# Summing two key tiles instead of four per denominator group in the last units of a shared-key attention

### What is the reference?

```python
nx = _rmsnorm(X, g1)
Q = (nx @ Wq.T).reshape(B, S, H, dk).transpose(0, 2, 1, 3)      # H = 4, dk = 32
Kc = nx @ Wkc.T
Vc = nx @ Wvc.T
scores = jnp.einsum('bhsd,btd->bhst', Q, Kc) * scale
attn = jax.nn.softmax(scores, axis=-1)
out = jnp.einsum('bhst,btd->bhsd', attn, Vc)
```

### Which lines change?

In the last two units of each batch (`u >= UNITS - SHORT`) GpSimd adds two key tiles per total: seven totals of one add each instead of four totals with ten adds. TensorE gets a group of denominator matmuls for each total, and these stand at the second pair of tiles behind the total's last one. The other twelve units keep the totals of four. The counts that the engines wait for come from tables of prefix sums.

```diff
--- before.py
+++ after.py
@@ -757,9 +757,12 @@
 UQ = 256
 UT = UQ // P
 SUMS = 3
-QUADS_OF_TILES = 3
-ADDS = 3 * QUADS_OF_TILES + 1
-SUMS_PER_UNIT = QUADS_OF_TILES + 1
+FOURS = [(0, 4), (4, 8), (8, 12), (12, 14)]
+TWINS = [(i, i + 2) for i in range(0, KT - 2, 2)]
+SHORT = 2
+SUMMED = [TWINS if u >= UNITS - SHORT else FOURS for u in range(UNITS)] * 2
+SUMS_BEFORE = [sum(len(x) for x in SUMMED[:U]) for U in range(2 * UNITS + 1)]
+ADDS_BEFORE = [sum(b - a - 1 for x in SUMMED[:U] for a, b in x) for U in range(2 * UNITS + 1)]
 GRP = 4
 
 
@@ -834,7 +837,8 @@
 
         def sums_with(T):
 
-            return T // KT * ADDS + min(3 * (T % KT // 4) + max(T % 4, 1), ADDS)
+            U, i = divmod(T, KT)
+            return min(ADDS_BEFORE[U] + sum(min(b - 1, max(i, a + 1)) - a for a, b in SUMMED[U] if a <= i), ADDS_BEFORE[U + 1])
 
         def block_of(U):
             return U % UNITS
@@ -1086,20 +1090,21 @@
 
                 for U in range(BATCH * UNITS):
                     between(U)
-                    for j in range(SUMS_PER_UNIT):
-                        T, n = U * KT + 4 * j, U * SUMS_PER_UNIT + j
+                    adds = ADDS_BEFORE[U]
+                    for j, (a, b) in enumerate(SUMMED[U]):
+                        T, n = U * KT + a, SUMS_BEFORE[U] + j
                         total = psum[:, n % SUMS, :, :]
                         pool.wait_ge(exp_done, T + 2)
                         if n >= SUMS:
                             pool.wait_ge(den_mm, n - SUMS + 1)
                         nc.gpsimd.tensor_tensor(total, pt[:, T % RING, :, :], pt[:, (T + 1) % RING, :, :],
                                                 ALU.add).then_inc(summed, 1)
-                        if j < QUADS_OF_TILES:
-                            for i in (2, 3):
-                                pool.wait_ge(exp_done, T + i + 1)
-                                pool.wait_ge(summed, U * ADDS + 3 * j + i - 1)
-                                nc.gpsimd.tensor_tensor(total, total, pt[:, (T + i) % RING, :, :],
-                                                        ALU.add).then_inc(summed, 1)
+                        for i in range(2, b - a):
+                            pool.wait_ge(exp_done, T + i + 1)
+                            pool.wait_ge(summed, adds + i - 1)
+                            nc.gpsimd.tensor_tensor(total, total, pt[:, (T + i) % RING, :, :],
+                                                    ALU.add).then_inc(summed, 1)
+                        adds += b - a - 1
 
             @block.tensor
             def _(pe):
@@ -1195,8 +1200,8 @@
                     last.then_inc(pv_mm, 1)
 
                 def sums(U, j):
-                    n = U * SUMS_PER_UNIT + j
-                    pe.wait_ge(summed, U * ADDS + min(3 * j + 3, ADDS))
+                    n = SUMS_BEFORE[U] + j
+                    pe.wait_ge(summed, ADDS_BEFORE[U] + sum(b - a - 1 for a, b in SUMMED[U][:j + 1]))
                     for h in range(HB):
                         last = nc.tensor.matmul(pvb[h * DK:(h + 1) * DK, UQ:2 * UQ], ones[:, :], psum[:, n % SUMS, h, :],
                                                 start=False, stop=False, skip_group_check=True)
@@ -1213,7 +1218,7 @@
                 def close(U):
                     values(U, KT - 2)
                     values(U, KT - 1)
-                    sums(U, SUMS_PER_UNIT - 1)
+                    sums(U, len(SUMMED[U]) - 1)
                     last_sums(U)
 
                 def post(U):
@@ -1257,8 +1262,9 @@
                             if gi > 0:
                                 values(U, 2 * gi - 2)
                                 values(U, 2 * gi - 1)
-                            if gi >= 3 and gi % 2 == 1:
-                                sums(U, (gi - 3) // 2)
+                            for j, (_, end) in enumerate(SUMMED[U]):
+                                if end // 2 + 1 == gi:
+                                    sums(U, j)
                             passes(gi, 1)
                     close(U)
                     post(U)
```

### Where does the old version spend its time?

One profiled execution on the slowest core, in us unless ns is written; L12 is line 12 of the kernel. 1 busy time (PEld: TensorE's weight loads), 2 busy tenths in 40 slices (PEclk: granted clock), 3 DMA queues, 4 the chain that ended last, 5 costly groups with the idle time before them and its releaser, 6 DMA issues. The chain is left out here.

```text
span 2072.0 us, 36812 instructions
## 1 busy us (share of the span) xinstructions
PE 1747.5 (84%) x13548; PEld 1314.7 (63%) x13548; DVE 1468.5 (71%) x3418; ACT 973.3 (47%) x2147; POOL 1032.7 (50%) x685
## 2 busy tenths in 40 slices
PE   3799999998599998799997689947899589978993
PEld 2677787776456664456664567635788467757782
DVE  5688777886588884588884678877777777864234
ACT  2455555565226666246565254423333254325664
POOL 3456555655137898258777156653000310265644
PEclk9899999999679999699999789978999889989997
DMA  5112211221100000000000033329500000016763
GB/s 171 70 70 81 76 66 71 78 80 45 42 1 1 2 1 1 0 1 1 2 1 1 1 103 98 99 79 230 111 1 1 1 1 1 15 51 203 206 219 113
DMA packets 78467, 124.07 MB, mean 60 GB/s; under 512 B 11824, under 2 KB 43440, under 8 KB 77776
## 3 DMA queue, kind: packets, MB, share of 16 engines
q1 hardware_dynamic: 73744, 112.31, 17.9%
q0 software_dynamic: 4544, 9.41, 1.3%
HBM read 59.19 MB, written 28.94 MB: 43 GB/s over the span
## 5 line engine op out<-in xcount | busy, mean ns | idle before, releaser
L1054 ACT ACTIVATE mb_pt<-mb_stb 128x1024 f32<-128x1024 f32 x256 | 249.2, 1020 | 136.5 <-PE mb_stb L1182 127.5
L919 DVE TENSOR_REDUCE mb_mxp<-mb_p1b 128x1 f32<-128x512 f32 x352 | 231.1, 683 | 39.5 <-PE mb_p1b L1166 35.5
L1101 POOL TENSOR_TENSOR mb_psum<-mb_psum,mb_pt 128x1024 f32<-128x1024 f32 x96 | 229.2, 2387 | 19.6 <-ACT mb_pt L1054 7.0
L1095 POOL TENSOR_TENSOR mb_psum<-mb_pt 128x1024 f32<-128x1024 f32 x64 | 152.3, 2380 | 164.0 <-ACT mb_pt L1054 164.0
L351 DVE TENSOR_TENSOR ma_tr<-ma_pbank,ma_cs 128x512 f32<-128x512 f32 x256 | 161.7, 682 | 66.3 <-PE ma_pbank L66 53.6
L2478 PE MATMUL mc_pv<-mc_pt,mc_v 128*128 128x256 f32 x544 | 147.0, 395 | 17.6 <-DVE mc_pt L2281 17.4
L441 POOL TENSOR_TENSOR ma_qt<-ma_tr,ma_swp 128x512 f32<-128x512 f32 x64 | 82.1, 1287 | 158.4 <-DMA ma_swp<-ma_tr 147.4
L1166 PE MATMUL mb_p1b<-mb_ks,mb_qs 96*128 96x512 f32 x352 | 152.7, 479 | 6.6 <-DVE mb_qs L912 3.4
L1182 PE MATMUL mb_stb<-mb_qs,mb_ks 98*128 98x512 f32 x512 | 147.5, 409 | 0.8 <-ACT mb_pt L1054 0.8
L1768 POOL TENSOR_TENSOR mc_frs<-mc_fve,mc_half 128x4 f32<-128x4 f32 x8 | 8.1, 1012 | 272.9 <-DVE mc_fve L1752 272.9
L490 ACT ACTIVATE ma_e<-ma_sbank,ma_mx 128x80 f32<-128x80 f32 x512 | 119.1, 365 | 49.8 <-DVE ma_mx L358 49.8
(11 more groups left out here) (405 smaller groups left out, 4759.2 us busy)
## 6 DMA issues: line engine op xcount, KB each, us to landing
ma_swp<-ma_tr SPq DMA_DIRECT2D x256, 128.0 KB, 2.0
md_wslot<-d_weights SPq DMA_DIRECT2D x39, 516.0 KB, 4.0
d_xs<-mw_blank SPq DMA_DIRECT2D x1, 16899.0 KB, 77.1
mb_gb<-b_gates SPq DMA_DIRECT2D x64, 256.0 KB, 3.3
md_xs<-d_xs SPq DMA_DIRECT2D x39, 131.0 KB, 3.3
md_work<-d_ret SPq DMA_DIRECT2D x8, 512.0 KB, 5.8
mg_X<-x SPq DMA_DIRECT2D x4, 512.0 KB, 9.9
ma_cs<-cs SPq DMA_DIRECT2D x1, 2048.0 KB, 9.8
```

The source lines that it names most:

```text
L919: nc.vector.tensor_reduce(mxp[:, r // NCH, r % NCH:r % NCH + 1], pass_bank(r), AXX, ALU.max).then_inc(p1_max, 1)
L1054: nc.scalar.activation(pt[:, T % RING, :, :].rearrange("p (b h) q -> p b (h q)", b=2), stb[:, 2 * (i % 2):2 * (i % 2) + 2, :], ACT.Exp, sc ...
L1095: nc.gpsimd.tensor_tensor(total, pt[:, T % RING, :, :], pt[:, (T + 1) % RING, :, :], ALU.add).then_inc(summed, 1)
L1101: nc.gpsimd.tensor_tensor(total, total, pt[:, (T + i) % RING, :, :], ALU.add).then_inc(summed, 1)
```

### How long did it take before?

| what | value |
|---|---|
| time, median of 3 runs | 2085.11 us (2077.88 to 2085.22) |
| the profiled execution | 2073.83 us, its span 2072.0 us |
| TensorE busy in the span | 1747.5 us (84%) |
| VectorE busy | 1468.5 us (71%) |
| GpSimd busy | 1032.7 us (50%) |
| ScalarE busy | 973.3 us (47%) |
| the attention's adds on GpSimd (L1095, L1101) | 152.3 + 229.2 us, 64 + 96 of them, 2380 and 2387 ns each |

### Did it help?

The kernel now needs 0.9% less time.

The kernel after takes 2062.53 us (median of 7 runs, 2057.33 to 2069.93); seven runs of the kernel before have a median of 2081.32 us (2077.88 to 2085.22). The ratio is 0.991, with a 95% interval of 0.9888 to 0.9932: 0.9% or 18.8 us less. That is beyond the fast end of the forecast range (2064).

What follows compares the result with a forecast made beforehand. It took GpSimd's ten adds to bound each batch's last unit, TensorE after the change; 5.3 us there plus 0.2 in the second-last, 2 x 5.5 = 11 us less, gave 2072 us, range 2064 to 2080.

Steps and rivals of the forecast that it cites:

- The cause: Last unit of each batch: GpSimd's ten gapless adds set the pace; with seven adds (16.7 us) TensorE does.
- first mis-sized term: Last unit of each batch: TensorE's work plus an exposed exponential makes some 23.5 us instead of 28.8, so 5.3 us go.
- an exposed exponential: Last unit: about 0.6 us of exponential, added to TensorE's 22.9 us of work.
- eight value pairs: Last unit: eight pairs of value matmuls on TensorE at 1.05 us each, the length of closing matmuls of the same shape.
- second mis-sized term: Second-last unit: 1.4 us of new TensorE work against about 1.6 us of waits for GpSimd at its end, gaining 0.2 us.
- 2 x 5.5 = 11 us: Both batches: the whole gain reaches the end, because the stages behind start when the batch closes.
- The clock: Last unit: TensorE's granted clock, 0.89 there, may stay at full and add perhaps a little gain; no size given.
- The way to the other side: Second-last unit loses 1.4 us, clock halves in load stage or last unit, adds gain nothing: about 2088 us; slower 0.05.

### Why the forecast had the cause right and the size too small

**The cause.** The forecast said that in the last unit of each batch GpSimd sets the pace with ten adds in a row, 1108.59 to 1133.10 us, and that taking three away hands the pace to TensorE. That is what happened, and it is the main cause. A unit's length is taken here from one evacuation (ScalarE's copy of the unit's result) to the next. With totals of two tiles in the last unit alone, the last unit of each batch fell from 28.7 and 28.8 to 21.9 us, 13.7 us in one launch, the same as in the whole change. TensorE's own work or clock was not the limit: three groups of denominator matmuls added without taking an add away left the last units at 28.7 and 28.8 us, and filling TensorE's waits with matmuls, which kept the granted clock at 1.00 (2.4 GHz) where it had been 0.50 (1.2 GHz), left them at 28.8 and 28.9.

The Trainium skill, in "GPSIMD Engine Reference", section 3.1 on elementwise work, gives about 2.6 cycles for each element of a two-input add on GpSimd; at the 1.2 GHz it names, an estimate for 1024 elements per partition is 2.2 us. The traces show 2.38 us for the 128x1024 add, so the page's figure comes out 7% low here.

**The last unit, first mis-sized term.** The forecast put the new last unit at 23.5 us; it is 21.9. The step that failed is the sum: it added the lengths of TensorE's rows, 1.19 for a score pair and 1.05 for a value pair, and 0.6 us for an exposed exponential. But TensorE's rows overlap. In the kernel after, a score pair starts at 1114.71, its value pair at 1115.83, the total's matmuls at 1116.71 and the next score pair at 1117.26: 1.12, 0.88 and 0.55 us. A round takes 2.55 us where the forecast's terms make 1.19 + 1.05 + 0.46 = 2.70. Taken by their starts, from the unit's first score pair (1102.62) to the end of its closing matmuls (1124.60), the pieces are:

| what | forecast, us | by the starts, us |
|---|---|---|
| eight score pairs | 9.5 | 9.2 |
| eight value pairs | 8.4 | 7.2 |
| seven totals | 3.2 | 3.6 |
| closing matmuls | 1.05 | 1.05 |
| transposes | 0.7 | 0.6 |
| waits for exponentials | 0.6 | 0.4 |
| together | 23.5 | 22.0 |

(From evacuation to evacuation it is 21.9: that stretch begins 0.14 us later and ends 0.06 us later.)

The value pairs are most of the error. The waits for exponentials are two, 0.21 and 0.18 us, near the start of the unit; none is exposed at the close. The spacing of the score pairs was in the trace of before (a score pair, then its value pair 1.12 us later):

```profile
1110.23 1.19 PE L1182 MATMUL mb_stb<-mb_qs,mb_ks 98*128 98x512 f32 x4
1111.35 1.07 PE L1193 MATMUL mb_pvb<-mb_pt,mb_v 128*32 128x256 f32 x16
```

So was that of a value pair with a total behind it, 0.89 us:

```profile
1087.68 1.07 PE L1193 MATMUL mb_pvb<-mb_pt,mb_v 128*32 128x256 f32 x16
1088.57 0.61 PE L1201 MATMUL mb_pvb<-mb_psum,mb_ones 128*32 128x256 f32 x8
```

The mis-sized sum is worth 3.1 us over both last units (they gained 6.8 and 6.9 us, 5.3 was forecast for each).

The Trainium skill, in "Perfetto Trace Analysis", section "Identifying the Most-Contended Engine", says that the busy share of matmuls is a poor measure of how near TensorE is to its limit, because pipelined matmuls look smaller in the trace. The trace bears out that the lengths of pipelined matmuls mislead, but here they are too long for a sum and not too short: the three lengths of a round add up to 2.87 us and the round takes 2.55.

**The second-last unit, second mis-sized term.** The forecast said that TensorE, busy 27.13 of 29.70 us there, hardly waits for GpSimd, and set 1.4 us of new matmuls against 1.6 us of waits at the unit's end: 0.2 us of gain. It gained 1.2 and 1.0 us. It too closed on GpSimd: ten adds without a gap from 1079.68 to 1104.32 us, and the last two groups of denominator matmuls each waited 0.81 us for them. Doubling three groups of matmuls there, with all adds kept, left the unit at 29.2 and 28.9 us, so TensorE had that much room. With the adds cut and no matmuls added it took 27.1 us, with the change 28.0. So the new matmuls cost 0.9 us and not 1.4, and what the chain held back was about 1.9 and not 1.6. In the last unit the same comparison gives 21.3 against 21.9 us, 0.6 us for the new matmuls; there a part of them falls into waits for ScalarE's exponentials. This term is worth 1.7 us over both batches.

**What of the time that gives.** Forecast 2 x 5.5 = 11 us, measured in the units 15.8 us. The rest of the way to the measured 18.8 us is within the ratio's interval, which spans some 14 to 23 us, and no trace assigns it. A further small part of the miss belongs to no mechanism: the kernel before had a median of 2085.11 us in the three runs known to the forecast and has 2081.32 in seven, from where the 11 us lead to 2070.3 and not to the 2072 that it named.

The code behind the attention, identical in all eight traces, took 936.0 to 937.8 us from the last evacuation to the end in four of them and 941.8 to 943.2 in the other four, without an order that follows the edits. The groups come apart between some 310 and 700 us behind that evacuation, far from the change; what parts them isn't known. One case is open: with totals of two in the second-last unit alone the ratio was 0.9954 (0.9934 to 0.9974), some 9 us, while its one trace, of the long group, shows 2.1 us in the units. Whether a shift of the later stages makes the short form more frequent wasn't tried.

**The clock.** The forecast hoped for a little more from a clock that stays at full. It did stay (1.00 in the last unit where it had been 0.88). It isn't a gain of its own: with TensorE's waits filled in the kernel before, the clock was 1.00 throughout the last unit and the unit was no shorter.

**The way to the other side** was a second-last unit that loses its 1.4 us of new TensorE work, adds that come no earlier than the exponentials allow, and a clock at half in the load stage behind the batch or in the last unit. The second-last unit gained 1.2 and 1.0 us. GpSimd did wait for exponentials (1.0 to 1.6 us before each of five adds there), but no total came late for TensorE. The clock stayed at full in the last unit; it was at half in the load stage between the batches, before the change and after it, and one more fall there cost the traced run some 2.7 us (last section). The loss that it describes exists in the earlier units, which carry the most first passes: with totals of two everywhere, the units before the last two grew from 30.1 to 31.4 us each, and the whole gain was gone (ratio 1.0004).

### What carries over to other kernels?

When work is moved between two engines, find in each stretch which engine's chain runs without a gap up to the event that closes the stretch; a TensorE that is 91% busy can still close on another engine's last result. Take an engine's cost per round from the starts of successive rows and not from their lengths, above all on TensorE. The same trade gained 6.8 us in a unit where GpSimd closed late and lost 1.3 us in one where it waited for its inputs, so choose it per unit.

### What did the hardware show that was not expected?

Between the batches, from the close of batch 1 to the first evacuation of batch 2, the kernel after took 87.85 us and the kernel before 85.19, with the same code. The windows of the kernel after show what goes with it:

```profile
886.32:891.32 5.00, 4.39 (x12) 2.43 (x12) 4.26 (x7) 2.18 (x4) 2.36 (x1) 0.84 0.00 0
891.32:896.32 5.00, 5.00 (x24) 2.62 (x23) 2.39 (x5) 1.82 (x2) 3.88 (x2) 0.50 0.00 0
```

The granted clock rose and fell back to half (1.2 GHz) about 55 us after the close, in the first unit of batch 2, right after the load stage and the first passes that ran at 0.50; in the kernel before the clock was 1.00 in the five microseconds at the same distance. The kernel with fewer adds and no added matmuls had the same fall and took 87.86 us; the other kernels took 85.1 to 85.3 (with totals of two in all units 86.51, of which 1.3 is its longer unit). So one more fall of the clock at the seam goes with 2.7 us here, in two traces of eight, and one trace of each kernel can't say how often it comes.
